# A new order of the parts within a slot, and the feature map of linear attention moved to VectorE as a maximum

### Which function is being tuned?

```python
def _feature_map(x):
    return jax.nn.elu(x) + 1.0
q = _feature_map(q)
k = _feature_map(k)
kv_cum = jnp.cumsum(jnp.einsum('bhtd,bhte->bhtde', k, v), axis=2)
numerator = jnp.einsum('bhtd,bhtde->bhte', q, kv_cum)
denominator = jnp.maximum(jnp.einsum('bhtd,bhtd->bht', q, jnp.cumsum(k, axis=2)), EPS)[..., None]
out = numerator / denominator
...
x = x + attn(layernorm(x))
# _L0_ffn_ref(layernorm(x)): shared expert, softmax gate, top 2 of 8 experts
scores = jax.nn.softmax(xf @ gate_w.T, axis=-1)
topk_w, topk_i = jax.lax.top_k(scores, 2)
...
y = jnp.einsum('ned,ne->nd', ye, comb)
x = x + (y + shared)
```

### What was edited?

The feature map was made in three steps: ScalarE wrote relu(-(z + b)) and relu(z + b) out of PSUM, took exp of minus the first, and GpSimd added the two (`MAP`). Now ScalarE makes only the first and its exp, and VectorE takes the larger of (z + b + 1) and that exp, reading z from PSUM; the banks of `Q` and `K` are therefore free only after `MAP`. The tile `above` is gone.

In the slot, `NORM` of a chunk stands at the start of the slot after the one in which its `RSTD` was, and its `X2T` behind `OT` of that slot. `XN` stands at the end of the odd slot, `LN1` at the start of the even one and `Q` in its middle. `QEO` (the query spread) stands behind `AV` of the odd slot, `KT` (the key transposes) at that slot's end, and `OWN` (the state kept for its own head) in the middle of the slot.

```diff
--- before.py
+++ after.py
@@ -115,7 +115,7 @@
 
 def slot(n):
     u, odd = n // 2, n % 2
-    core, prev = n < NC, 0 <= n - 1 < NC
+    core, prev, back = n < NC, 0 <= n - 1 < NC, 0 <= n - 2 < NC
     front = u + 1 < NU
     halves = [h for k in beats_of_slot(n) for h in (first_half(k), second_half(k))]
     if n == block_slot(0):
@@ -130,14 +130,12 @@
         o.append(("T", n - 1))
     if blocks is not None:
         o.append(("ROUTEC", blocks))
+    if back:
+        o.append(("NORM", n - 2))
     if core:
         o.append(("A", n))
-        if n % CPB:
-            o.append(("OWN", n))
-    if 0 <= n - 2 < NC:
-        o.append(("X2T", n - 2))
     if front:
-        o.append(("MAP", u + 1) if odd else ("XN", u + 1))
+        o.append(("MAP", u + 1) if odd else ("LN1", u + 1))
     if not core:
         o += shared_rows(n)
     o += halves[0]
@@ -146,16 +144,18 @@
     o += halves[1]
     if prev:
         o.append(("OT", n - 1))
-    if front and odd:
-        o.append(("QEO", u + 1))
+    if back:
+        o.append(("X2T", n - 2))
     if core:
+        if n % CPB:
+            o.append(("OWN", n))
         o += [("MASK", 4 * n + 2), ("MASK", 4 * n + 3)]
     if logits is not None:
         o.append(("LG", logits))
     if blocks is not None:
         o += scatters(blocks, 0)
     if front:
-        o.append(("V", u + 1) if odd else ("LN1", u + 1))
+        o.append(("V", u + 1) if odd else ("Q", u + 1))
     o += halves[2]
     if prev:
         o.append(("OP", n - 1))
@@ -169,15 +169,15 @@
         o += [("TABLE", blocks)] + scatters(blocks, 1)
     if odd and u + 2 < NU:
         o.append(("STATS", u + 2))
-    if front:
-        o.append(("KT", u + 1) if odd else ("Q", u + 1))
     if core:
         o.append(("AV", n))
+    if odd and front:
+        o.append(("QEO", u + 1))
     if blocks is not None:
         o += scatters(blocks, 2)
     o += halves[3]
     if prev:
-        o += [("RSTD", n - 1), ("NORM", n - 1)]
+        o.append(("RSTD", n - 1))
     if core and n % CPB != CPB - 1:
         o.append(("U", n))
     if logits is not None:
@@ -188,6 +188,10 @@
         o += [("K", u + 1), ("EXP", u + 1)]
     if odd and 0 <= (n - 3) // 2 < NU and n >= 3:
         o.append(("Z", (n - 3) // 2))
+    if odd and front:
+        o.append(("KT", u + 1))
+    if odd and u + 2 < NU:
+        o.append(("XN", u + 2))
     if core:
         o += shared_rows(n)
     for h in halves[4:]:
@@ -200,7 +204,7 @@
 ATT_MATS = ("q", "k", "v", "o")
 NMAT = 5 + 2 + 2 * NE
 LEAD = [("STATS", 0), ("XN", 0), ("LN1", 0), ("Q", 0), ("K", 0), ("EXP", 0), ("MAP", 0), ("QEO", 0), ("V", 0),
-        ("KT", 0), ("STATS", 1)]
+        ("KT", 0), ("STATS", 1), ("XN", 1)]
 ORDER = LEAD + [p for n in range(SLOTS) for p in slot(n)]
 assert len(set(ORDER)) == len(ORDER)
 assert [k for name, k in ORDER if name == "GATH"] == list(range(NB))
@@ -214,7 +218,7 @@
 
 def assign_banks():
     place = {key: i for i, key in enumerate(ORDER)}
-    emptied_by = {"A": "MASK", "RANK": "ROUTEC", "LGT": "ROUTEA"}
+    emptied_by = {"Q": "MAP", "K": "MAP", "A": "MASK", "RANK": "ROUTEC", "LGT": "ROUTEA"}
     users = [0] * BANKS
     emptied = [-BANKS + i for i in range(BANKS)]
     for i, (name, k) in enumerate(ORDER):
@@ -259,7 +263,7 @@
         ident, causal, ones = const("ident"), const("causal"), const("ones")
         rank = const("rank").rearrange("p (c e) -> p c e", e=NE)
         bqk, bsh = const("bqk"), const("bsh")
-        bqk_minus = sb("bqk_minus", [P, 2 * KC])
+        bqk_minus, bqk_plus = sb("bqk_minus", [P, 2 * KC]), sb("bqk_plus", [P, 2 * KC])
 
         x_in = sb("x_in", [P, X_RING, 2, D])
         x2 = sb("x2", [P, X2_RING, 2, D])
@@ -267,7 +271,6 @@
         xT_hi, xT_lo = sb("xT_hi", [P, KC, 2 * P], F32R), sb("xT_lo", [P, KC, 2 * P], F32R)
         q_map, k_map = sb("q_map", [P, 2, KC, 2 * P]), sb("k_map", [P, 2, KC, 2 * P])
         q_eo = sb("q_eo", [P, 2, KC, 2, 2, P])
-        above = sb("above", [P, 2, KC, 2 * P])
         k_tok = sb("k_tok", [P, 2, 2, D])
         v_slot = sb("v_slot", [P, 2, 2, VROW])
         work = sb("work", [P, NG, 4, P])
@@ -494,14 +497,6 @@
                     for i in range(2):
                         pool.tensor_scalar(shift1[:, k % 2, i:i + 1], mv1[:, k % 2, i, 0:1], rstd1[:, k % 2, i:i + 1],
                                            -1.0, ALU.mult, ALU.mult).then_inc(shift1_ready, 1)
-                if name == "MAP":
-                    pool.wait_ge(exp_ready, 2 * k + 2)
-                    pool.wait_ge(freed(("Q", k)), fills(("Q", k)))
-                    pool.wait_ge(freed(("K", k)), fills(("K", k)))
-                    pool.tensor_tensor(q_map[:, k % 2, :, :], q_map[:, k % 2, :, :], above[:, 0, :, :],
-                                       ALU.add).then_inc(q_mapped, 1)
-                    pool.tensor_tensor(k_map[:, k % 2, :, :], k_map[:, k % 2, :, :], above[:, 1, :, :],
-                                       ALU.add).then_inc(k_mapped, 1)
                 if name == "OWN":
                     pool.wait_ge(freed(("U", k - 1)), fills(("U", k - 1)))
                     if k >= 2:
@@ -593,6 +588,7 @@
                     u, i = k // 2, k % 2
                     pe.wait_ge(q_spread, 2 * u + 2)
                     pe.wait_ge(k_mapped, u + 1)
+                    pe.wait_ge(freed(("K", u)), fills(("K", u)))
                     for r in range(4):
                         pe.wait_ge(freed(("A", 4 * k + r)), frees(("A", 4 * k + r)))
                     for kc in range(KC):
@@ -637,6 +633,7 @@
                                                  att_hi[2][:, kc, :], att_lo[2][:, kc, :], False, kc == KC - 1)
                 if name == "KT":
                     pe.wait_ge(k_mapped, k + 1)
+                    pe.wait_ge(freed(("K", k)), fills(("K", k)))
                     for i in range(2):
                         for kc in range(KC):
                             at = D * i + P * kc
@@ -838,18 +835,11 @@
                     act.wait_ge(filled(p), fills(p))
                     if name == "Q" and k >= 2:
                         act.wait_ge(filled(("T", 2 * k - 3)), fills(("T", 2 * k - 3)))
-                    if k > 0:
-                        act.wait_ge((q_mapped, k_mapped)[which], k)
                     z = (q_map, k_map)[which]
                     for c in range(KC):
                         at = KC * which + c
                         act.activation(z[:, k % 2, c, :], bank(p)[:, 2 * P * c:2 * P * (c + 1)], ACT.Relu, scale=-1.0,
                                        bias=bqk_minus[:, at:at + 1]).then_inc(below_ready, 1)
-                    for c in range(KC):
-                        at = KC * which + c
-                        last = act.activation(above[:, which, c, :], bank(p)[:, 2 * P * c:2 * P * (c + 1)], ACT.Relu,
-                                              bias=bqk[:, at:at + 1])
-                    last.then_inc(freed(p), 1)
                 if name == "EXP":
                     for which in range(2):
                         z = (q_map, k_map)[which][:, k % 2, :, :]
@@ -857,6 +847,7 @@
                         act.activation(z, z, ACT.Exp, scale=-1.0).then_inc(exp_ready, 1)
                 if name == "QEO":
                     act.wait_ge(q_mapped, k + 1)
+                    act.wait_ge(freed(("Q", k)), fills(("Q", k)))
                     for eo in range(2):
                         act.activation(q_eo[:, k % 2, :, :, eo, :],
                                        q_map[:, k % 2, :, :].rearrange("p k (i n) -> p k i n", i=2), ACT.Copy,
@@ -1031,6 +1022,16 @@
                     dve.wait_ge(xT_hi_ready, k + 1)
                     dve.tensor_tensor(xT_lo[:, :, :], bank(p)[:, :].rearrange("p (k n) -> p k n", k=KC),
                                       f32(xT_hi[:, :, :]), ALU.subtract).then_inc(freed(p), 1)
+                if name == "MAP":
+                    for which in range(2):
+                        q = (("Q", "K")[which], k)
+                        z = (q_map, k_map)[which]
+                        dve.wait_ge(exp_ready, 2 * k + which + 1)
+                        for c in range(KC):
+                            at = KC * which + c
+                            dve.scalar_tensor_tensor(out=z[:, k % 2, c, :], in0=bank(q)[:, 2 * P * c:2 * P * (c + 1)],
+                                                     scalar=bqk_plus[:, at:at + 1], in1=z[:, k % 2, c, :], op0=ALU.add,
+                                                     op1=ALU.max).then_inc(((q_mapped, k_mapped)[which], freed(q))[c], 1)
                 if name == "MASK":
                     a = ("A", k)
                     dve.wait_ge(filled(a), fills(a))
@@ -1284,11 +1285,12 @@
 
             dve.wait_ge(const_loaded, 16)
             dve.tensor_scalar(bqk_minus[:, :], bqk, -1.0, None, ALU.mult).then_inc(set_up, 1)
+            dve.tensor_scalar(bqk_plus[:, :], bqk, 1.0, None, ALU.add).then_inc(tables_set, 1)
             dve.tensor_copy(base[:, 0, :], const("base")).then_inc(tables_set, 1)
```

(4 more changed lines are left out.)

### Where does the old version spend its time?

How to read it: one execution, slowest core, us unless ns; L and a number is a source line. 1 busy time by engine, 2 the same in 40 slices (tenths; PEclk the granted TensorE clock), 3 DMA queues, 4 the chain that set the end, 5 groups by cost and what they waited for, 6 DMA issues and landing times.

```text
span 710.5 us, 15338 instructions
## 1 busy us (share of the span) xinstructions
PE 559.9 (79%) x5108; PEld 504.9 (71%) x5108; DVE 392.2 (55%) x1247; ACT 385.7 (54%) x831; POOL 373.9 (53%) x408
## 2 busy tenths in 40 slices
PE   3368687858847997989798969886988687999970
PEld 2257576747737886868687869785977677999970
DVE  3453546635654675557655765576548644655440
ACT  4535655546644864676457646764673244555530
POOL 3233644564263557555755575557646755454432
PEclk9678998979987998999989998999899889999995
DMA  3211031210111123312331223122222332333232
GB/s 114 74 39 46 31 89 47 68 54 16 30 61 47 31 62 83 68 31 61 77 75 32 61 69 83 32 61 69 66 33 54 83 61 38 62 47 74 47 45 22
DMA packets 27074, 39.85 MB, mean 56 GB/s; under 512 B 3964, under 2 KB 20220, under 8 KB 26984
## 3 DMA queue, kind: packets, MB, share of 16 engines
q0 software_dynamic: 14784, 24.11, 17.7%
q1 hardware_dynamic: 12184, 14.63, 6.6%
q10 hardware_dynamic: 32, 0.13, 0.1%
HBM read 18.95 MB, written 20.04 MB: 55 GB/s over the span
## 4 chain that ended last, share of the span: by engine, by line
PE 32%; issue 15%; POOL 15%; DMA 13%; DVE 13%; ACT 10%; POOLq 1%; DVEq 0%; ACTq 0%; SPq 0%
DMA out<-late,tok_of 11%; PE ps L581 7%; PE ps L583 7%; PE ps L582 7%; POOL xs_rows L541 4%; DVE work L1039 2%; PE ps L652 2%; POOL late L553 2%; POOL k_map L503 2%; PE ps L675 1%; DMA xs_rows<-rows,row_at 1%; POOL rstd L491 1%; ACT k_map L846 1%; POOL q_map L501 1%; POOL rstd L517 1%
## 5 line engine op out<-in xcount | busy, mean ns | idle before, releaser
L565 POOL DMA_INDIRECT out<-late,tok_of x63 | 100.6, 1597 | 94.4 <-DMA out<-late,tok_of 51.1
L964 ACT ACTIVATE late<-ps,w_of 128x256 f32<-128x256 f32 x63 | 29.7, 471 | 103.4 <-DMA out<-late,tok_of 60.4
L1039 DVE TENSOR_TENSOR work<-ps,cst 128x512 f32<-128x512 f32 x128 | 81.6, 678 | 0.1
L553 POOL DMA_INDIRECT late<-xs_rows,block_row x63 | 63.8, 1012 | 18.7 <-issue 18.1
L1282 DVE TENSOR_TENSOR hbT_lo<-ps,hbT_hi 128x256 fp32r<-128x256 f32 x63 | 26.7, 424 | 67.8 <-ACT hbT_hi L957 60.1
L541 POOL DMA_INDIRECT xs_rows<-rows,row_at x56 | 55.7, 995 | 15.2 <-issue 14.9
L890 ACT ACTIVATE rows<-x,shift,rstd 128x256 f32<-128x256 f32 x32 | 19.3, 604 | 59.4 <-POOL shift L520 59.4
L1088 DVE TENSOR_TENSOR x2T_lo<-ps,x2T_hi 128x256 fp32r<-128x256 f32 x32 | 13.4, 420 | 55.2 <-ACT x2T_hi L899 55.2
L501 POOL TENSOR_TENSOR q_map<-q_map,above 128x512 f32<-128x512 f32 x16 | 20.4, 1274 | 44.4 <-ACT k_map L857 44.4
L693 PE MATMUL ps<-cst,rows 128*128 128x128 f32 x64 | 15.2, 323 | 33.9 <-ACT rows L890 33.8
L581 PE MATMUL ps<-dn_hi,hbT_hi 128*128 x126 | 38.0, 302 | 4.4 <-DVE hbT_lo L1282 4.3
(11 more groups left out here) (245 smaller groups left out, 2173.5 us busy)
## 6 DMA issues: line engine op xcount, KB each, us to landing
x_in<-in_x SPq DMA_DIRECT2D x16, 256.0 KB, 3.1
out<-x SPq DMA_DIRECT2D x16, 256.0 KB, 2.1
late<-in_w_up SPq DMA_DIRECT2D x9, 256.0 KB, 2.6
late<-in_w_down SPq DMA_DIRECT2D x9, 256.0 KB, 2.9
late<-in_w_att SPq DMA_DIRECT2D x4, 256.0 KB, 4.6
late<-xs_rows,block_row POOLq DMA_INDIRECT x63, 2.9
out<-late,tok_of POOLq DMA_INDIRECT x63
xs_rows<-rows,row_at POOLq DMA_INDIRECT x56, 2.5
```

What stands on the lines that cost most here:

```text
L553: pool.indirect_dma_start(xs[k % XS_RING].bitcast(I32), None, xs_rows, bass.IndirectOffsetOnAxis(block_row[:, k:k + 1], 0)).then_inc(gathe ...
L565: pool.indirect_dma_start(out, bass.IndirectOffsetOnAxis(tok_of[:, k:k + 1].bitcast(U32), 0), y[k % Y_RING], None, compute_op=ALU.add).the ...
L964: act.activation(y[k % Y_RING], bank(p)[:, 0:D], ACT.Copy, scale=w_of[:, k:k + 1]).then_inc(freed(p), 1)
L1039: dve.tensor_tensor(work[:, k % 4, :, :], bank(a)[:, :].rearrange("p (j n) -> p j n", j=4), causal.unsqueeze(1).to_broadcast([P, 4, P]), A ...
```

### How long did it take before?

| | before |
|---|---|
| median of 3 runs | 715.2 us (714.59 to 715.73) |
| profiled execution | 712.44 us, span 710.5 us |
| TensorE products busy | 559.9 us (79%) |
| VectorE busy | 392.2 us (55%) |
| ScalarE busy | 385.7 us (54%) |
| GpSimd busy | 373.9 us (53%) |
| granted TensorE clock, mean | 0.909 |

### What was predicted before the run?

No engine was taken as full; TensorE's waits on late-issued parts bound the kernel. Of 73.3 us, about 62 were reachable and 40% counted as gain, about 25 us: 715 - 25 = 690 us, range 672 to 710.

### Did it help?

Run time went down by 2.9%.

The kernel after takes 695.4 us (median of 4 runs, 693.8 to 695.9). Its ratio to the kernel before is 0.9709, with a 95% interval of 0.9676 to 0.9741, against four runs of that kernel in the same series (714.6 to 718.5 us). That is some 20 us less, and 695.4 us lies inside the range given.

A forecast was written before the change was run, and what follows sets the result against it.

The forecast's parts named there:

- TensorE's idle time sits behind parts issued too late, no engine being full: In the 32 chunk slots: TensorE busy 559.9 of 710.5 us, idle behind parts another engine issued too late.
- NORM would be hidden by the work put between it and X2T: Second normalisation: attention scores, masks and expert halves go before X2T, against TensorE's 33.8 us wait there.
- the first normalisation would be hidden by a slot boundary: Between XN and LN1: a slot boundary against TensorE's 30.6 us wait, whose longest, 10.8 us at the start, cannot be hidden.
- removed waits uncover the next ones: Adds into the output, ScalarE's in-order evictions and PSUM banks come next, so 40% of 62 us is gained, about 25.
- the 62 us of waits counted: TensorE's waits that the order can reach: 73.3 us together, without the 10.8 us first-normalisation wait at the start.
- The three waits the sum began with: TensorE's waits before X2T (33.8 us), LN1 (30.6 us) and the key transposes (8.9 us), together 73.3 us.
- The chain of adds into the output: Adds into the output: named among the next waits that removed waits uncover; no size of its own given.
- little would come from the clock: TensorE's clock over the kernel: expected to add little to the gain of about 25 us; no size given.
- the maximum on VectorE would cost 27 us there: Feature map: 64 added VectorE instructions at 0.42 us, about 27 us on an engine 55% busy.
- the 31 us given for ScalarE: Feature map: 64 ScalarE instructions of 0.48 us taken off, 31 us.
- The way to a slower kernel named beforehand: VectorE's MAP, ahead of masks and experts' low halves, waits for exp: 27 us on the path, about 722 us; slower 0.11.
- GpSimd's queue no longer stands 44.4 us: GpSimd at the feature map's sum: taking off 32 sums of 1.27 us (41 us) also removes a 44.4 us queue stand.

### Why was the prediction right, and where it was not?

The main cause of the 20 us is that ScalarE no longer stands waiting for GpSimd. Before, the second normalisation on ScalarE (`NORM`) stood in the list right behind `RSTD`, in which GpSimd makes its shift, and ScalarE stood there 59.4 us in all until the shift came, with the first normalisation (`XN`), the shared expert and other evictions queued behind it. With `NORM` one slot boundary later it stands 14.3 us. Moving `NORM` alone back to its old place in the kernel after brings the wait to 54.7 us and the time to 724.2 us, 4.6% above the kernel after (ratios to the kernel before 1.0153 and 0.9709).

The shift itself comes no sooner. In one slot of the kernel before, a variance ready at 344.75 us was taken up by GpSimd at 351.59: ahead of it stood the `rstd` of the first normalisation, whose variance VectorE had only at 347.66, and two row scatters of 1.0 us. Six such slots make 44.7 of the 59.4 us. In the kernel after, GpSimd is as late there (6.7 to 6.9 us), but ScalarE waits at most 2.3 us of it.

**That TensorE's idle time sits behind parts issued too late, no engine being full: right in the main.** The prediction gave TensorE's busy share for the whole span; in the chunk slots alone, from the first scores to the last, it was busy 422.2 of 524.1 us, so the reading holds there too. The new order with the old feature map took 700.7 us, ratio 0.9799, some 14 of the 20 us; the new feature map in the old order took 712.7 us, ratio 0.9989, no difference that can be measured.

**That NORM would be hidden by the work put between it and X2T, its reader on TensorE: the outcome was right, the distance named was not the lever.** TensorE's wait at the transposes of `X2T` did fall, from 33.8 to 5.6 us. But with `NORM` alone put back (724.2 us) the distance from `NORM` to `X2T` was greater still; there the wait at `X2T` was gone and the one at `LN1`, the transposes of the first normalisation, was 87.6 us. What counts is the distance from GpSimd's `RSTD` to ScalarE's `NORM`. The prediction read TensorE's waits and took the engine named there for the cause; that engine was itself waiting, and its own row, 59.4 us for GpSimd's shift, stood in the same view. The Trainium skill, in "Perfetto Trace Analysis", Optimization Strategy, says to find the gaps of the contended engine and the instruction that will update the semaphore it waits on. The trace here agrees when the step is taken more than once: 33.8 us at TensorE lead to ScalarE, 59.4 us there to GpSimd, and 32.0 us there to VectorE's variance of the first normalisation.

**That the first normalisation would be hidden by a slot boundary between `XN` on ScalarE and `LN1` on TensorE: wrong.** TensorE's wait at `LN1` rose from 30.6 to 39.2 us. The first two units, at the start, make 17.7 and 18.9 us of these; the other 14 rose from 12.9 to 20.3 us. In the kernel after, `XN` is mostly held by a full queue and not by an empty wait: in 9 of the 14 units ScalarE has no gap in the 5 us ahead of it. One of them, at the end of an odd slot, with no gap from 301.79 us on:

```profile
301.79 0.23 ACT L903 ACTIVATE r_e<-r_a 128x32 f32<-128x32 f32 x1 [0.95 <-DVE r_a L1101]
301.93 0.58 ACT L870 ACTIVATE o_slot<-ps 128x512 f32<-128x512 f32 x1
302.41 1.32 ACT L852 ACTIVATE q_eo<-q_map,cst 128x512 f32<-128x512 f32 x2
303.75 1.28 ACT L943 ACT_TABLE_LOAD   x1
...
307.00 0.58 ACT L866 ACTIVATE k_tok<-ps 128x512 f32<-128x512 f32 x1
307.48 1.08 ACT L824 ACTIVATE xn<-x_in,shift,rstd 128x256 f32<-128x256 f32 x2
```

The query spread (1.32 us), a table load (1.28 us) and the shared expert stand ahead of `XN` there, and TensorE waited 1.25 us for it. "ScalarE: Activation LUTs" of the Trainium skill, What ACT_TABLE_LOAD costs, gives about 1283 ns for one load; the 15 loads at that line of the kernel after average 1283 ns too. Still the move is worth having: with it undone the kernel took 700.2 us, ratio 0.9804, with 11.9 us of TensorE's waits at `X2T` instead of 5.6, and 10.7 us at the transposes of `OT` instead of none, though its wait at `LN1` was only 21.5 us. An earlier `XN` was not tried.

**That removed waits uncover the next ones, so that 25 us remain of the 62 us of waits counted: the total nearly right, its parts not.** The prediction said 690 us, and 695.4 us was measured. The three waits the sum began with (at `X2T`, at `LN1` and at the key transposes) went from 73.3 to 46.4 us (33.8 + 30.6 + 8.9 against 5.6 + 39.2 + 1.6), which is 26.9 us. TensorE's idle time fell by only 12.5 us. That the total came near is in part luck: one of the two large waits did not shrink, and 6.0 us of busy time, of which the prediction expected little, made up for part of it. What came back shows in the rows: 13.2 us at the gate's product, which follows `X2T` closely, and 11.5 us for PSUM banks that now stay with `Q` and `K` until VectorE's maximum (4.3 + 4.0 + 3.2), while 6.8 us of another bank wait went away. The chain of adds into the output, also named as the next limit, did not grow: ScalarE's wait for it fell from 60.4 to 37.8 us.

**That little would come from the clock: perhaps mis-sized.** TensorE's busy time for the same 5108 products fell by 6.0 us, a third of the 18.5 us, while the mean granted clock went from 0.909 to 0.917. Whether the clock is the whole of it stays open: with the second normalisation (`NORM` and `X2T`) put back in the kernel after, the same products took 550.5 us at 0.910.

**That the maximum on VectorE would cost 27 us there: right in size, and covered.** It took 27.8 us of VectorE's busy time (0.476 us each, against 0.42 by the subtraction of that shape that the prediction went by; the instructions overlap a little, as 64 of 0.476 us would be 30.4). The work taken off was less than the 31 us given for ScalarE, whose busy time fell by 20.6 us; GpSimd's fell by 38.6 us, against 41. The way to a slower kernel named beforehand, that the maximum and the bank reuse would lie on the path, was real in kind: the 11.5 us of bank waits. It was outweighed, and with the map on VectorE the new order is faster by some 6 us (0.9709 against 0.9799). In the profiled executions, whose spans lie 7.5 us apart, 6.1 us of that is busy time of TensorE (560.0 against 553.9) and only 1.4 us idle time. That GpSimd's queue no longer stands 44.4 us waiting to make the sum was of no use by itself: in the old order with the new map it waited 112.9 us for VectorE's variance instead of 32.0.

The gains do not add. In the old order the move of the second normalisation (`NORM` and `X2T`) alone gave a ratio of 0.9934, and taking it out of the new kernel cost all of the 20 us (1.0031): the other moves and the new map are worth nothing while ScalarE still stands at `NORM` in front of `XN`. What shortens TensorE's busy time when the maximum is on VectorE in the new order, and what the new places of `KT`, `QEO` and `OWN` give, was not isolated.

### What carries over to other kernels?

When the busiest engine waits for another, look up what that other one waits for, in the same view, until you come to an engine that is working or to a queue whose head is blocked by something unrelated. Where each engine walks one list in order, put a part that needs another engine's late result one stage later, so that nothing urgent stands behind it while it waits. Work taken off an engine that is only late, not full, can turn into more waiting there (32.0 to 112.9 us on GpSimd here, with the time of the kernel unchanged).

### What was not expected of the hardware?

The busy time of the same 5108 products lay between 550.5 us (with the second normalisation put back, span 711.6 us) and 564.3 us (with it moved alone in the old order, span 706.7 us), at mean granted clocks of 0.910 and 0.909. So TensorE's busy time does not follow its mean clock here, and does not tell which kernel is faster. The mean clock was lowest, 0.897, in the slowest kernel (`NORM` alone put back, span 721.2 us) and higher, 0.917, in the fastest; whether it makes the time or follows from the waits is not shown. A scalar added and the maximum with a second operand, out of PSUM at 128x256, took VectorE 0.476 us, where a subtraction of that shape took 0.42.
